# Rounding three weight pieces on GpSimd, and weighted sums behind the transposes of their step

### What is the reference?

```python
q = (x @ Wq.T).reshape(B, N, 12, 32)
k = (x @ Wk.T).reshape(B, N, 12, 32)
v = (x @ Wv.T + bv).reshape(B, N, 12, 32)
a = einsum('bnhd,bmhd->bhnm', q, k) * SCALE + adj[:, None, :, :]
a = where(all(a == 0, axis=-1)[..., None], -inf, a)
a = nan_to_num(softmax(a, axis=-1))
o = einsum('bhnm,bmhd->bnhd', a, v).reshape(B, N, 384)
out = layernorm(x + o @ Wo.T + bo)          # B = 16, N = 512
```

### What does the change do?

GpSimd makes the high parts of weight pieces 5, 6 and 7 (the third 128 columns of K and of Q, and Wo), each just ahead of the low part that it made already. ScalarE made them at the steps 2, 4 and 12. And in each step the pieces of a weighted sum come behind the step's transposes instead of ahead of them.

```diff
-W_ROUNDED_AT = {2: 5, 4: 6, 12: O_PIECE}
...
+            def w_high_part(i):
+                w, cols = W_PIECES[i]
+                pool.wait_ge(w_loaded[i], 16)
+                nc.gpsimd.tensor_scalar(w_hi[:, w, :, cols], w_raw(i), 1.0, None, ALU.mult).then_inc(w_hi_by_pool, 1)
+
             def w_low_part(i):
                 w, cols = W_PIECES[i]
-                pool.wait_ge(w_hi_ready, i + 1)
+                if i == V_PIECE:
+                    pool.wait_ge(w_hi_ready, V_PIECE + 1)
+                else:
+                    pool.wait_ge(w_hi_by_pool, i - V_PIECE)
                 nc.gpsimd.tensor_tensor(w_lo[:, w, :, cols], w_raw(i), w_hi[:, w, :, cols].bitcast(F32),
                                         ALU.subtract).then_inc(w_lo_by_pool, 1)
...
             pool.wait_ge(mask_ready, A)
-            for i in range(W_BY_VECTOR, len(W_PIECES)):
+            w_low_part(V_PIECE)
+            for i in range(V_PIECE + 1, len(W_PIECES)):
+                w_high_part(i)
                 w_low_part(i)
...
                     scores(s + SCORES_AHEAD)
-                for i, m in pv_pieces(s):
-                    weigh_v(i, m)
                 if s < TURN_BANKS:
...
                 turn_p(s)
+                for i, m in pv_pieces(s):
+                    weigh_v(i, m)
                 for n, (steps, kind, index, b, own) in enumerate(CHUNKS):
...
-                if s in W_ROUNDED_AT:
-                    w_high_part(W_ROUNDED_AT[s])
```

More of the change, by code:

```diff
@@ L228, in build @@
         warm_ready, cleared, ident_ready, mask_ready = sem("warm_ready"), sem("cleared"), sem("ident_ready"), sem("mask_ready")
+        w_hi_by_pool = sem("w_hi_by_pool")
         w_hi_ready, w_lo_by_vector, w_lo_by_pool = sem("w_hi_ready"), sem("w_lo_by_vector"), sem("w_lo_by_pool")
```

### What did one profiled run look like?

The page is one execution under the profiler, slowest core; times in us unless marked ns, Lnnn a source line. Parts: engine busy times, 40 slices in busy tenths (PEclk is TensorE's granted clock), DMA queues, the critical chain, the costliest instruction groups (busy, mean ns, idle before and its releaser), DMA issues.

```text
span 163.6 us, 3454 instructions; the slowest of 8 cores (161.9 to 163.6 us)
## 1 busy us (share of the span) xinstructions
PE 155.5 (95%) x1023; PEld 114.2 (70%) x1023; DVE 129.2 (79%) x331; ACT 120.0 (73%) x291; POOL 51.5 (31%) x92
## 2 busy tenths in 40 slices
PE   7899999997999999999999999999999999999960
PEld 2377789885656878567885779984499945867760
DVE  0447489798557999848988889989799997998793
ACT  3457479989969998877986868966779867995200
POOL 2004203103899582000330002940000783641112
PEclk9999999999999999999999999999999999999999
DMA  4797999993299002568549800002950012010022
GB/s 138 218 285 192 256 245 166 273 238 81 54 274 240 14 4 64 128 182 179 160 101 227 193 0 0 4 2 64 201 119 4 0 50 96 4 50 0 4 96 96
DMA packets 10674, 19.23 MB, mean 118 GB/s; under 512 B 1696, under 2 KB 4768, under 8 KB 10656
## 3 DMA queue, kind: packets, MB, share of 16 engines
q1 hardware_dynamic: 10656, 19.01, 46.6%
HBM read 8.00 MB, written 1.57 MB: 58 GB/s over the span
## 4 chain that ended last, share of the span: by engine, by line
PE 85%; ACT 4%; DMA 4%; DVE 2%; issue 2%; SPq 1%; POOLq 0%; POOL 0%; ACTq 0%; DVEq 0%
PE turn_bank L599 27%; PE chunk_bank L491 21%; PE o_bank L619 14%; PE score_bank L588 13%; DMA x_cols<-x_t 4%; PE score_bank L491 3%; PE chunk_bank L570 2%; PE score_bank L582 2%; PE o_bank L491 1%; ACT p_rows L717 1%; PE chunk_bank L545 1%; PE chunk_bank L522 1%; DVE kq_parts L832 1%; PE turn_bank L522 1%; ACT kq_parts L731 1%
## 5 line engine op out<-in xcount | busy, mean ns | idle before, releaser
L717 ACT ACTIVATE p_rows<-p_rows,neg_max 128x512 f32<-128x512 f32 x96 | 68.6, 717 | 8.5 <-DVE neg_max L810 8.0
L810 DVE CUSTOM_DVE_ANT_0 p_rows<-score_bank,adj_rows 128x512 f32<-128x512 f32 x96 | 63.5, 681 | 0.5 <-PE score_bank L588 0.5
L599 PEld LDWEIGHTS turn_bank<-ident,p_rows 128*128 128x128 f32 x384 | 45.7, 140 | 22.5 <-ACT p_rows L717 8.7
L599 PE MATMUL turn_bank<-ident,p_rows 128*128 128x128 f32 x384 | 59.0, 276 | 0.3 <-ACT p_rows L717 0.3
L765 ACT ACTIVATE pt<-turn_bank 128x512 f32<-128x512 f32 x50 | 29.6, 592 | 16.4 <-PE turn_bank L599 15.9
L588 PE MATMUL score_bank<-kq_stack 96*128 96x512 f32 x92 | 40.3, 438 | 0.6 <-DMA kq_stack<-kq_parts 0.6
L949 DVE COPY pt<-turn_bank 128x512 f32<-128x512 f32 x46 | 31.7, 689 | 10.3 <-PE turn_bank L599 9.6
L619 PE MATMUL o_bank<-pt,v_rows 128*32 128x512 f32 (+1 forms) x224 | 24.6, 540 | 0.0
L588 PEld LDWEIGHTS score_bank<-kq_stack 96*128 96x128 f32 x92 | 17.4, 189 | 2.1 <-issue 1.3
L717 ACT ACTIVATION_READ_ACCUMULATOR p_rows<-p_rows,neg_max 128x1 f32 x96 | 18.2, 190 | 0.0
L434 POOL TENSOR_TENSOR ot_lo<-o_cols,ot_hi 128x512 fp32r<-128x512 f32 x3 | 3.9, 1290 | 31.1 <-ACT ot_hi L756 31.1
(11 more groups left out here) (111 smaller groups left out, 208.6 us busy)
## 6 DMA issues: line engine op xcount, KB each, us to landing
kq_stack<-kq_parts SPq DMA_DIRECT2D x72, 128.0 KB, 3.8
adj_rows<-adj SPq DMA_DIRECT2D x8, 256.0 KB, 6.3
x_cols<-x_t SPq DMA_DIRECT2D x6, 256.0 KB, 8.3
resid<-x SPq DMA_DIRECT2D x2, 768.0 KB, 6.6
out<-resid SPq DMA_DIRECT2D x8, 192.0 KB, 1.9
pt<-w SPq DMA_DIRECT2D x6, 192.0 KB, 6.3
pt<-w SPq DMA_DIRECT2D x1, 576.0 KB, 8.4
resid<-w SPq DMA_DIRECT2D x1, 576.0 KB, 5.4
```

What stands on the lines that cost most here:

```text
L599: last = pe.transpose(turn_bank[u % TURN_BANKS][:, m * P:(m + 1) * P], p_rows[:, u % SLOTS, m * P:(m + 1) * P], ident[:, :])
L717: nc.scalar.activation(p_rows[:, u % SLOTS, :], p_rows[:, u % SLOTS, :], ACT.Exp, bias=neg_max[:, u:u + 1], scale=-1.0, accum_out=row_sum[ ...
L810: nc.vector.tensor_tensor_reduce(p_rows[:, u % SLOTS, :], score_bank[u % SCORE_BANKS][:, :], adj_rows[:, t, :], -1.0, BIG, ALU.add, ALU.mi ...
```

### How long did it take before?

| | |
|---|---|
| time, median of 3 runs | 165.43 us (165.34 to 165.45) |
| the profiled execution's own time | 165.49 us |
| its span, slowest core | 163.6 us (all cores 161.9 to 163.6) |
| TensorE busy | 155.5 us, 95% |
| VectorE busy | 129.2 us, 79% |
| ScalarE busy | 120.0 us, 73% |
| GpSimd busy | 51.5 us, 31% |
| chain that ended last | TensorE 85% |

### What was expected?

TensorE was taken to bound the kernel where both parts act. 165.43 - 0.3 + 0.4 gave about 165.5 us, put at 165.4 us as two smaller roundings may give back 0.1 us; range 164.4 to 166.3 us.

### What happened to the run time?

The edit cost 1.3% of the run time.

The kernel after takes 167.81 us (median of 6 runs) where before took 165.64 us beside it: the ratio is 1.013 (95% interval 1.0079 to 1.0181), so about 2.2 us slower. The prediction had 165.4 us and a range up to 166.3 us.

The account below looks back on a forecast made before the run.

Parts of the forecast that it names:

- The earlier transposes feed the copies sooner: Transposes moved ahead of the weighted sum release the copies earlier; TensorE was not waiting for these, so no gain was counted.
- a full TensorE: From 100 to 120 us TensorE is busy 20.00 of 20.00 us, so work taken from ScalarE pays only where TensorE waits.
- The rounding of the weights on GpSimd gives 0.3 us: Wo's rounding leaves ScalarE at 38.09 us; the transposes' 0.27 us wait at 40.48 us goes: gain 0.3 us.
- Keeping it whole: The 0.55 us hole at 37.68 us is ended by the transfer of the stacks, not ScalarE, so it stays.
- The seams cost 0.02 us for each of 18 steps, 0.4 us in all: At steps with a sum, scores or chunk behind it no longer load weights under transposes: net 0.02 us each, 0.4 us.
- The strongest way to the other side: Cheaper seam behind the sum and the hole before 41 us closing whole, 0.8 us: 164.6 us; faster in all 0.37.

### Why was the prediction wrong?

The kernel became about 2 us slower because the weighted sums had covered ScalarE's exponential, and no longer did. In a step TensorE makes scores, a sum and transposes. The transposes need the exponential of this very step; the sum does not, as its operands are copies made earlier. With the sum ahead, TensorE spent 0.6 to 1.9 us on it while the exponential ended. With the sum behind, TensorE reached the transposes 0.3 us after the scores' start and stood until the exponential was done: 0.64 us at step 18, 0.45 us at step 36, 0.38 us at step 53, 1.84 us in six steps. With the order alone changed the steps grew by 3.07 us, some 2.2 us of it waits of the transposes; with the rounding alone they shrank by 1.2 us; the two add up to the 1.9 us by which the whole change lengthened the steps.

Point by point:

- *The earlier transposes feed the copies sooner, and TensorE was not waiting for these.* With this the prediction charged the move of the sum with its seams alone, the joints between transposes, sum and scores, and put new waits at nothing. This is the step that failed: the waits were some 2.2 us. It looked at what the transposes release and not at what they need. The trace of before shows no wait of TensorE in those steps just because the sum stood in its place. In step 36 the exponential started 0.09 us ahead of the scores and took 0.72 us, and the transposes would have been due 0.32 us behind the scores; the missing 0.3 us and more could be read there. Nor does a full TensorE exclude a wait: from 100 to 120 us it is busy for 20.00 of 20.00 us before and after, and after there is the wait of 0.13 us of step 66 in it, under the modelled ends. With the sums moved one step earlier, behind the transposes still, the waits went, and 1.9 us came back between the first and the last scores on stacked operands. That is the evidence that the cover was what mattered, and not the order of transposes, sum and scores as such.
- TensorE cannot help itself by taking the sum first. The Trainium skill, PSUM — Partial Sum Buffer, section "Engine vs sequencer instructions", says that weight loads may overlap running matmuls, but that "MATMULs start and complete in program order". The trace agrees: in step 36 the sum starts 0.58 us behind the delayed transposes, though nothing that it reads was late.
- *The rounding of the weights on GpSimd gives 0.3 us.* The mechanism was right and the size was not: on seven of the eight cores the transposes at step 15 waited 1.2 us, and 1.05 us of that went; with 0.14 us at step 7 the gain was 1.2 us. The prediction read 0.27 us from the eighth core, where the scores of step 13 waited 0.55 us for a late transfer of their operands. Steps 12 to 15 together took 7.53 us there and 7.53 to 7.55 us on the others, so that wait had taken the place of a part of the same hole. Keeping it whole was right only in part: 0.34 us of it stands on that core after the change.
- *The seams cost 0.02 us for each of 18 steps, 0.4 us in all.* About right: up to 0.04 us in a step and some 0.5 us in the 16 of these steps that can be compared, so this term did not make the miss. In the steps that wait another 0.4 us came with the wait: the sum followed the transposes after 0.56 to 0.59 us instead of 0.53 us. There the first weight load of the transposes starts at most 0.03 us ahead of them, and 0.05 to 0.21 us ahead where nothing is waited for. This is a reading of the starts and was not tried by itself.
- *The strongest way to the other side was a larger gain, 164.6 us.* The named rival looked the wrong way. The forecast was nearly even between faster (0.37) and slower (0.32), but every term of the slower side was a seam, and none a wait.
- TensorE did come to wait for copies. At steps 22 and 87, 0.27 us together, the transposes wait until VectorE has copied the unit two before out of the bank that they write. In step 22 (core 5) the exponential ended 0.14 us and the copy 0.30 us behind the scores' start, and the transposes started at 0.44 us. Step 87 holds no sum: VectorE divides a sum that ended later, at step 85, and copies unit 85 behind that. This is read from the timelines and was not tried alone.

### What carries over to other kernels?

On an engine that works in program order, work that depends on nothing recent is a filler, and its place is ahead of the instruction whose operand is still being made. A trace with no idle time ahead of an instruction does not say that its operand was early: compare the end of its producer with the start of whatever stands ahead of it before that is moved. And read a wait on all cores before it is put into a sum, as one core can show it in another place.

### What did the runs show of the hardware?

GpSimd takes 3.12 us to round 128 x 1152 elements where ScalarE takes 1.15 us, and still the steps became 1.2 us shorter in all with the rounding there, as GpSimd had stood idle for 10.2 us ahead of Wo's low part: on core 0 it was ready with that part at 33.7 us, where before it began on it at 39.3 us. Most steps repeat to 0.01 us between cores and between runs, while the start of the steps differs by up to 3 us between the cores of one run. A difference of 1 us is thus seen at once in the steps, and hardly in the time of the slowest core, whose interval with the rounding alone moved was 1% wide.
